# First transfers, shorter calls on GpSimd and VectorE, and a new order in a fused decoder layer

### Which function is being tuned?

```python
XBC = silu(einsum('hoc,bthc->btho', W_XBC, x) + b_XBC)      # X 16, Bm 64, Cm 64
logA = einsum('hoc,bthc->btho', W_logA, x)[..., 0] + b_logA
cum = cumsum(logA)                                           # over the tokens
A_ss = where(causal, exp(cum_i - cum_j), 0)
Y = einsum('bhij,bjhc->bihc', A_ss * einsum('bihn,bjhn->bhij', Cm, Bm), X)
x = layernorm(x + ((gate * Y) @ W_out.T + b_out))
x = layernorm(x + attention(x, ctx) @ proj_w + proj_b)       # 16 heads, softmax over 77
x = layernorm(x + relu(x @ W1 + b1) @ W2 + b2)
```

### What was edited?

- The first weights (`wtc`) and then x tile 4 are issued from ScalarE's queue. The token bias rows are SyncE's first transfers, the other bias rows a pair of their own (`load_rows2`) behind `wb`. The bias tile is cleared by GpSimd, in two parts, instead of by VectorE in one.
- GpSimd's adds of the residual and its weight subtractions (`x_resid`, `w1_lo`, `w2_lo`) are in four calls each, instead of one, two and two. `w2_hi` on ScalarE comes earlier, and so do the `w2_lo` calls.
- VectorE's helpers `y_out`, `norm_stats`, `o_norm` and `hidden` are split in two or three, so that other calls can stand between their parts; the operations are the same.
- TensorE starts with 8 fills instead of 12, and has single fills between its first calls.
- The lists of all five queues are in a new order, with new PSUM banks. The first list below, TensorE's, is cut after its opening.

```diff
-            fill(0, 12)
+            fill(0, 8)
             tok(4, 0, 2)
+            fill(4, 1)
             tok(0, 4, 6)
+            fill(0, 1)
             tok(1, 0, 2)
-            tok(2, 4, 6)
-            bc(0, 0, 0, 2)
-            keys(4)
-            tok(3, 0, 6)
-            fill(5, 1)
-            tok(5, 2, 4)
-            tok(6, 0, 6)
-            values(2)
-            cum(0, 3)
-            gate(0, 4)
-            bc(0, 1, 0, 6)
+            fill(4, 1)
+            cum(0, 4)
+            tok(2, 0, 6)
+            bc(0, 0, 2, 4)
+            keys(0)
+            tok(3, 6, 2)
+            tok(5, 0, 4)
+            gate(0, 6)
+            values(7)
+            gate(1, 6)
+            tok(6, 0, 2)
+            bc(0, 1, 4, 6)
+            cum(1, 0)
+            cum(2, 1)
             tok(7, 2, 4)
             ecum(0, 0)
-            cum(1, 1)
-            gate(1, 2)
-            cum(2, 3)
-            ecum(1, 1)
...
                 eng.dma_start(wtc[:, :], a["wtc"]).then_inc(ld_wt, DMA)
 
-            def load_rows():
-                act.wait_ge(br_zero, 1)
-                for r in range(2):
-                    eng.dma_start(braw[r:r + 97:32, :], a["brow"]).then_inc(ld_br, DMA)
+            def load_x(t):
+                eng.dma_start(xt[:, t, :, :], a["xt"][t]).then_inc(ld_x[t], DMA)
 
             def silu_table():
...
             start()
-            load_rows()
+            load_x(4)
             silu_table()
             tok(4, 0)
             tok(4, 1)
             tok(0, 0)
             tok(0, 1)
             tok(1, 0)
+            cum_hi(0)
             tok(1, 1)
...
+            query(2)
+            p_soft(1, 0)
+            p_soft(1, 1)
             p_sum(0)
+            w2_hi()
             x1_turn(3)
-            query(2)
-            mx_turn(1)
...
                 eng.memset(ones, 1.0).then_inc(one, 1)
-                eng.memset(braw[0:98, :], 0.0).then_inc(br_zero, 1)
...
             def rows2():
+                dve.wait_ge(ld_br2, 2 * DMA)
                 eng.tensor_copy(brow[0:98, ROW:], braw[0:98, ROW:]).then_inc(br2_top, 1)
...
-            def y_out(n):
+            def y_add(n):
                 yt = yT[:, n % 2, :, :].rearrange("p u t -> p (u t)")
                 dve.wait_ge(y_mm, n + 1)
                 dve.wait_ge(y_dec, n + 1)
                 eng.tensor_tensor(yt, b_y[n][:, 0:256], yt, ALU.add).then_inc(y_sum, 1)
+
+            def y_mul(n):
                 dve.wait_ge(gate_T, n // GT + 1)
                 dve.wait_ge(y_sum, n + 1)
...
-            def norm_stats(k, n, bk, resid, r):
+            def norm_add(k, n, bk, resid, r):
+                eng.tensor_tensor(r, bk[:, 0:D], resid, ALU.add).then_inc(ln_add[k], 1)
+
+            def norm_stats(k, n, r):
                 s_ = st[:, k, n, :]
-                eng.tensor_tensor(r, bk[:, 0:D], resid, ALU.add).then_inc(ln_add[k], 1)
...
+            def rows_zero():
+                eng.memset(braw[0:98, 0:ROW], 0.0).then_inc(br_zero, 1)
+                eng.memset(braw[0:98, ROW:], 0.0).then_inc(br_zero, 1)
...
             def w1_lo(k):
+                k, c = k // 2, slice(512 * (k % 2), 512 * (k % 2) + 512)
                 pool.wait_ge(w1_top, 1)
-                eng.tensor_tensor(w1l[:, k, :], w1r[:, k, :], w1h[:, k, :].bitcast(F), ALU.subtract).then_inc(w1_rest, 1)
+                eng.tensor_tensor(w1l[:, k, c], w1r[:, k, c], w1h[:, k, c].bitcast(F), ALU.subtract).then_inc(w1_rest, 1)
 
             def w2_lo(k):
-                k = slice(4 * k, 4 * k + 4)
+                k = slice(2 * k, 2 * k + 2)
                 pool.wait_ge(w2_top, 1)
                 eng.tensor_tensor(w2l[:, k, :], w2r[:, k, :], w2h[:, k, :].bitcast(F), ALU.subtract).then_inc(w2_rest, 1)
...
-            def x_resid():
+            def x_resid(n):
                 pool.wait_ge(ld_b, DMA)
                 pool.wait_ge(ld_xr, DMA)
-                eng.tensor_tensor(xr[:, :, :], xr[:, :, :], bo.unsqueeze(1).to_broadcast([128, NT, D]), ALU.add).then_inc(x_bias, 1)
+                eng.tensor_tensor(xr[:, n, :], xr[:, n, :], bo, ALU.add).then_inc(x_bias, 1)
...
+            rows_zero()
             tri_mat()
-            zeros2()
+            la_zero()
+            sel_fill()
             zeros()
             rb_fill()
             ind_fill()
-            la_zero()
+            zeros2()
+            la_ones()
             other_mats()
-            la_ones()
+            x_resid(0)
+            x_resid(1)
+            w1_lo(0)
+            w1_lo(1)
             decayed_pre()
             decay(0, 0)
             decay(0, 1)
+            w1_lo(2)
+            w1_lo(3)
             decay(1, 0)
-            x_resid()
             decay(1, 1)
-            w1_lo(0)
+            decay(2, 0)
+            x_resid(2)
             rstd(0, 0)
-            decay(2, 0)
+            rstd(0, 1)
             decay(2, 1)
             decay(3, 0)
-            rstd(0, 1)
-            decay(3, 1)
-            sel_fill()
             x1_bias(0)
+            x_resid(3)
             x1_bias(1)
             rstd(0, 2)
+            decay(3, 1)
+            x1_bias(2)
             rstd(0, 3)
+            w2_lo(3)
+            x1_bias(3)
             rstd(1, 0)
-            w1_lo(1)
-            x1_bias(2)
             rstd(1, 1)
-            x1_bias(3)
             x2_bias(0)
-            x2_bias(1)
+            w2_lo(2)
+            w2_lo(1)
+            w2_lo(0)
             rstd(1, 2)
             rstd(1, 3)
-            w2_lo(0)
-            w2_lo(1)
             rstd(2, 0)
+            x2_bias(1)
             x2_bias(2)
             rstd(2, 1)
+            x2_bias(3)
             rstd(2, 2)
-            x2_bias(3)
             rstd(2, 3)
 
         @block.sync
...
+            def load_rows():
+                sp.wait_ge(br_zero, 1)
+                for r in range(2):
+                    eng.dma_start(braw[r:r + 97:32, 0:ROW], a["brow"][:, 0:ROW]).then_inc(ld_br, DMA)
+
+            def load_rows2():
+                sp.wait_ge(br_zero, 2)
+                for r in range(2):
+                    eng.dma_start(braw[r:r + 97:32, ROW:], a["brow"][:, ROW:]).then_inc(ld_br2, DMA)
...
-            load_x(4)
+            load_rows()
             load_x(0)
             load_x(5)
             load_wb()
+            load_rows2()
...
             load_w1()
+            rows(0)
             load_resid()
-            rows(0)
             rows(1)
```

More of the change, by code:

```diff
@@ L525, in ffn1 @@
                 bk = b_ffn1[g, j] = banks.take(pe, k, 2, (h_top, 4 * g + j + 1), (h_full, 4 * g + j + 1))
-                pe.wait_ge(w1_rest, 2)
+                pe.wait_ge(w1_rest, 4)
                 pe.wait_ge(x2_rest, GT * (g + 1))
@@ L538, in ffn2 @@
                 bk = b_ffn2[n] = banks.take(pe, k, 1, (ln_add[2], n + 1))
-                pe.wait_ge(w2_rest, 2)
+                pe.wait_ge(w2_rest, 4)
                 for m in range(8):
@@ L623, in _ @@
-            state_turn(3, 0)
[L624 to L639, removed]
-            score(1, 4)
-            mx_turn(2, 0)
+            diff(0, 0, 2)
@@ new lines, in _ @@
+            diff(0, 1, 4)
+            bc(1, 0, 0, 6)
+            gmat(0, 0, 2)
+            pre_state(4)
+            ecum(1, 5)
+            cum(3, 0)
+            gmat(0, 1, 2)
+            diff(1, 0, 6)
+            state_turn(0, 4)
+            diff(1, 1, 0)
+            state_in(0, 5)
+            inter(0, 2)
+            y(0, 3)
+            gmat(1, 0, 4)
+            state_turn(1, 0)
+            gmat(1, 1, 6)
+            diff(2, 0, 0)
+            bc(1, 1, 2, 4)
+            diff(2, 1, 0)
@@ new lines, in _ @@
+            inter(1, 6)
+            y(1, 7)
+            out_proj(0, 6)
+            ecum(2, 7)
+            out_proj(1, 2)
+            gmat(2, 0, 3)
+            state_in(1, 2)
+            diff(3, 0, 5)
+            gmat(2, 1, 0)
+            state_turn(2, 2)
+            x1_turn(0, 5)
+            gmat(3, 0, 6)
+            x1_turn(1, 3)
+            query(0, 2)
+            inter(2, 0)
+            y(2, 1)
+            state_in(2, 0)
+            score_max(0, 2)
+            query(1, 0)
+            out_proj(2, 1)
@@ new lines, in _ @@
+            mx_turn(0, 0)
+            diff(3, 1, 2)
+            score_max(1, 4)
+            state_turn(3, 0)
+            ecum(3, 1)
+            gmat(3, 1, 2)
+            score(0, 4)
+            mx_turn(1, 0)
+            x1_turn(2, 1)
+            inter(3, 2)
+            y(3, 3)
+            query(2, 0)
+            score(1, 4)
+            out_proj(3, 0)
+            pv(0, 1)
+            score_max(2, 2)
+            x1_turn(3, 0)
+            pv(1, 6)
+            mx_turn(2, 7)
+            query(3, 0)
@@ L642, in _ @@
+            attn_proj(0, 7)
             score_max(3, 0)
             score(2, 4)
-            attn_proj(0, 0)
+            attn_proj(1, 0)
             mx_turn(3, 1)
[L646 to L651, removed]
-            fill(2, 1)
[L653 to L658, removed]
@@ L659, in _ @@
-            ffn1(0, 2, 4)
```

(179 more changed lines are left out.)

54 lines of the change are left out of this document (9 added, 45 removed).

### Where does the old version spend its time?

The page is one execution under the profiler, slowest core; times in us unless marked ns, Lnnn a source line. Parts: engine busy times, 40 slices in busy tenths (PEclk is TensorE's granted clock), DMA queues, the critical chain, the costliest instruction groups (busy, mean ns, idle before and its releaser), DMA issues.

```text
span 126.8 us, 3551 instructions; the slowest of 8 cores (124.8 to 126.8 us)
## 1 busy us (share of the span) xinstructions
PE 112.0 (88%) x1510; PEld 92.4 (73%) x1510; DVE 74.6 (59%) x172; ACT 68.1 (54%) x117; POOL 44.0 (35%) x61
## 2 busy tenths in 40 slices
PE   6936999998999993999999999699799997999950
PEld 5615969776878881778878879577557997999940
DVE  2013443134424569696798576357779949996581
ACT  0405755599999886536152806646822874970000
POOL 6840000000094598066337010006444395005241
PEclk9995555579999999599999999999999999999998
DMA  3999990005000000000000370000000000000121
GB/s 105 159 271 278 285 353 21 0 0 173 4 6 9 6 5 3 0 0 5 3 5 0 54 282 5 0 5 0 5 0 0 0 5 0 0 3 5 41 82 42
DMA packets 3504, 7.04 MB, mean 56 GB/s; under 512 B 536, under 2 KB 2584, under 8 KB 3232
## 3 DMA queue, kind: packets, MB, share of 16 engines
q1 hardware_dynamic: 3328, 6.58, 17.8%
q10 hardware_dynamic: 160, 0.23, 0.7%
HBM read 6.22 MB, written 0.52 MB: 53 GB/s over the span
## 4 chain that ended last, share of the span: by engine, by line
PE 62%; DVE 17%; ACT 8%; DMA 5%; issue 4%; POOL 2%; ACTq 1%; POOLq 0%; DVEq 0%
PE banks L543 7%; PE banks L374 6%; PE banks L532 6%; DMA b_raw<-in_brow 5%; PE banks L273 5%; PE banks L425 4%; PE banks L327 3%; PE banks L442 3%; PE banks L385 3%; PE banks L512 3%; PE banks L397 2%; DVE bx_main L1027 2%; PE banks L364 2%; DVE y_turned L1000 2%; DVE hidden L1090 2%
## 5 line engine op out<-in xcount | busy, mean ns | idle before, releaser
L1278 POOL TENSOR_TENSOR ln<-ln,w_tok 128x1 f32<-128x1 f32 x12 | 6.9, 574 | 40.0 <-DVE ln L1022 40.0
L532 PE MATMUL banks<-x_turned,w_top 128*128 128x256 f32 x64 | 12.1, 289 | 0.7 <-DVE bx_main L1087 0.7
L719 ACT ACTIVATE decay<-banks 128x1024 f32<-128x1024 f32 x8 | 8.1, 1035 | 7.0 <-PE banks L364 7.0
L751 ACT ACTIVATE bx_prefix<-banks,n_valid 77x1024 f32<-77x1024 f32 x8 | 8.7, 1108 | 5.9 <-PE banks L485 5.9
L543 PE MATMUL banks<-w_top,hidden 128*128 128x256 f32 x64 | 11.8, 283 | 0.0
L1248 POOL TENSOR_TENSOR xd_prefix<-bx_prefix,decay_prefix 128x512 f32<-128x512 f32 x1 | 1.6, 1619 | 27.2 <-ACT decay_prefix L698 27.2
L983 DVE TENSOR_TENSOR decay<-banks,decay 128x1024 f32<-128x1024 f32 x8 | 9.8, 1221 | 2.2 <-POOL decay L1271 1.2
L1271 POOL TENSOR_SCALAR_AFFINE_SELECT decay<-decay 128x1016 f32<-128x1016 f32 x8 | 9.0, 1125 | 5.4 <-ACT decay L719 5.4
L273 PE MATMUL banks<-w_tok,x_turned 32*128 32x178 f32 (+1 forms) x128 | 10.5, 465 | 0.3 <-DVE la L954 0.3
L532 PEld LDWEIGHTS banks<-x_turned,w_top 128*128 128x128 f32 x64 | 10.0, 191 | 0.9 <-issue 0.9
L543 PEld LDWEIGHTS banks<-w_top,hidden 128*128 128x128 f32 x64 | 10.1, 192 | 0.0
(11 more groups left out here) (142 smaller groups left out, 267.4 us busy)
## 6 DMA issues: line engine op xcount, KB each, us to landing
w_raw<-in_w SPq DMA_DIRECT2D x2, 1024.0 KB, 8.4
x_turned<-in_xt SPq DMA_DIRECT2D x8, 128.0 KB, 5.4
w<-in_w SPq DMA_DIRECT2D x1, 768.0 KB, 8.5
kv_w<-in_kvw SPq DMA_DIRECT2D x1, 512.0 KB, 5.9
x_resid<-in_x SPq DMA_DIRECT2D x1, 512.0 KB, 4.1
out<-xd_prefix SPq DMA_DIRECT2D x4, 128.0 KB, 1.7
b<-in_b SPq DMA_DIRECT2D x1, 384.0 KB, 9.3
w_bc<-in_wb SPq DMA_DIRECT2D x1, 256.0 KB, 6.1
```

The costliest lines, as they stand in the source:

```text
L532: last = eng.matmul(bk[:, BANK * i:BANK * i + GW], w[:, kk, 128 * m:128 * m + 128], ut[:, x, g, kk, :], start=kk == x == 0 and w is w1h, s ...
L719: eng.activation(E[:, h % 4, :, :, :].rearrange("p r q t -> p (r q t)"), b_diff[h], ACT.Exp).then_inc(decay_exp, 1)
L751: eng.activation(PT[:, n % 2, 2 * d:2 * d + 2, :, :].rearrange("p q e t -> p (q e t)"), b_s[n][0:S, 2 * BANK * d:2 * BANK * d + 2 * BANK], ...
L1278: eng.tensor_tensor(s_[:, 9:10], s_[:, 8:9], mhalf, ALU.pow).then_inc(ln_rstd[k], 1)
```

### How fast was the old version?

| what | value |
|---|---|
| time, median of 3 runs | 128.8 us (128.33 to 137.2) |
| profiled execution | 128.58 us, span of the slowest core 126.8 us |
| TensorE busy | 112.0 us (88%) |
| VectorE busy | 74.6 us (59%) |
| ScalarE busy | 68.1 us (54%) |
| GpSimd busy | 44.0 us (35%) |
| chain that ended last | TensorE 62%, VectorE 17%, ScalarE 8%, DMA 5%, issue 4%, GpSimd 2% |

### Did it help?

The kernel now needs 2.8% less time.

| | before | changed |
|---|---|---|
| time, median | 128.56 us (4 runs) | 125.06 us (4 runs, 124.35 to 126.69) |
| ratio | 1 | 0.9721, 95% interval 0.9651 to 0.979 |
| span of the cores in the profiled execution | 124.8 to 126.8 us, mean 126.1 | 119.3 to 125.0 us, mean 121.65 |

The kernel is faster by 2.8%, some 3.5 us. The mean core gained more, 4.4 us, but the cores lie further apart, and the slowest one sets the time. Some executions are slower than the rest of the same kernel, and the ratios leave these out while the medians keep them; the profiled execution of the changed kernel, 126.69 us with a late core 4, is one. So its rows are read on core 0, where nothing else is said, and times of stages are means over the eight cores. In the other three executions the mean core took 121.1 to 121.9 us and the slowest 122.6 to 123.4.

The account below looks back on a forecast made before the run. Bound by its opening until about 35 us, then mostly by TensorE, interrupted where VectorE stands still. 4.5 + 3 + 3.5 + 0.7 - 2 = 9.7 us, so 119.1 us from 128.8, range 114.5 to 124.5.

Parts of the forecast that it names:

- the opening, 4.5 us for the bias rows plus 3 us for the clock: Until about 35 us: bias rows issued first land at about 4.5 us, gaining 4.5; TensorE's clock staying up gains 3.
- all that hangs on them 4.5 us earlier: Start of the kernel: with the bias rows at about 4.5 us, everything depending on them was to come 4.5 us earlier.
- strongest way to no gain: Clock falls in the opening anyway, first tiles land later, new order opens gaps where TensorE was full: about 129 us.
- The clock term: TensorE from 10 to 30 us: 19.25 us of work shrink to about 11; worth up to 6 us, counted as 3.
- The stalls, 3.5 us: Three VectorE calls of 2.60, 2.45 and 2.41 us lose half through GpSimd calls halved and partly moved: 3.5 us.
- The third stall: VectorE's 2.41 us call in the feed-forward part, forecast to lose half, within the 3.5 us for three calls.
- the tail: End of the kernel: a bias add of GpSimd leaves it, for 0.7 us.
- The 2 us set against the gain: Deduction of 2 us for ScalarE's w2 copy, now in the attention stage, and TensorE absorbing part of an earlier start.

### Why was the prediction wrong?

It said 119.1 us, in a range of 114.5 to 124.5, and the kernel took 125.06. The direction was right; the sum was 9.7 us, and 3.5 came.

**The main cause of the outcome.** The gain has two parts, and the smaller one is where 7.5 us were forecast. Outside the opening it comes from GpSimd's long calls no longer standing beside VectorE's calls in the chain. Moving three of them in the kernel before, whole and with nothing else changed, gave 2.6 us (125.84 against 128.44, ratio 0.9807), and joining the pieces again at their new places in the changed kernel cost nothing (124.17 us). The new opening alone gave 1.5 us (127.24 against 128.77). That is more than the 3.5 us of the whole, as the rest of the new order loses some again: the changed kernel with the opening of before gained only 1.3 us (127.45 against 128.79). The loss is told below.

**Step that failed: the opening, 4.5 us for the bias rows plus 3 us for the clock.** With the opening alone changed, the kernel gained 1.5 us, not 7.5. The rows themselves came nearly as forecast: VectorE starts to copy them at 4.8 us on the mean core of the changed kernel, 3.5 us earlier than before. The first eviction starts at 7.12 us, 2.8 us earlier than the 9.94 of before. But "all that hangs on them 4.5 us earlier" left out what the early order asks for next. On core 0 TensorE then waited 2.58 us for the mask, until 16.0, and ScalarE 1.28 us for w1, which landed at 23.2. So the opening's end moved by 2.5 us on the mean core, from 34.2 to 31.7. The prediction had named late tiles, new gaps and a falling clock as its strongest way to no gain, and had counted against them only in the 3 us.

**The clock term failed in its form.** It took one clock for all cores. The same projection, 16 matmuls, takes 0.89 us on a core at the full clock of 2.4 GHz and 1.57 on one at 1.2. By this measure (1.4 to 1.6 us) all cores fell to the low level together before, from 12 to 25 us, after waits of 1.5 to 2.7 us for the rows. In the changed kernel each core still falls, at its own time: six of them at about 16 us, behind a wait of 2.1 to 3.2 us for the mask, and one at about 10 us, without that wait. The last, also without it, takes 1.57 us for every projection from 4.8 to 20.0 us; it ends its opening at 34.9 us and sets the time of this execution. The quickest core ends its opening at 30.0 us, and before it was 32.7 to 35.3, so the latest core gained 0.3 us of the mean's 2.5. In the three other executions the slowest core lies 1.3 to 2.1 us above the mean, where it was about 1.0 before. So the spread costs under 1 us there, and most of the miss is on the mean core too. The Trainium skill, "TensorE: Matmul & The Clock Gate", section "What's actually happening", describes the low clock as the resting state that activity releases, by a ratio set by how busy the engine has been. By that rule, a wait taken out of the opening should bring the clock back: with the longest waits moved, five cores ended at about 119 us and three at 124 to 126 (128.06 us in all), and with the waits filled by idle matmuls the time stayed at 0.967 of before. So the trace agrees on the quick cores only, and what makes a core fall in spite of that is left open.

**The stalls, 3.5 us: the right size by luck.** The prediction let three VectorE calls of 2.60, 2.45 and 2.41 us lose half (that is 3.7 us, put as 3.5), by GpSimd calls of half the length, "partly moved to idle stretches". What came is two of the stalls almost in full and next to nothing from the third: the three calls moved whole shortened the middle, from the end of the opening to the second feed-forward product, by 3.5 us on the mean core (74.16 to 70.64). The first two long VectorE calls took 0.42 and 0.81 us there. The lengths did nothing measurable, and a piece can still stall a call: beside three pieces in a row a VectorE call took 1.50 us in place of 0.42.

**The third stall and the tail were worth next to nothing.** The subtraction of 2.41 us in the feed-forward part shrank to 0.70. Yet the stretch that it stands in, from the first matmul of the first feed-forward product to the first of the second, took 11.6 us before and 12.1 after, with a projection of 0.9 us moved into it; that leaves some 0.4 us by estimate. The trace of before had it, in the window from 98 to 108 us (length, TensorE's busy time first):

```profile
98.00:108.00 10.00, 9.29 (x78) 9.11 (x77) 7.94 (x17) 6.77 (x15) 5.96 (x4) 1.00 0.01 2
```

TensorE was busy 9.29 of 10 us, so by this row the stall could return 0.7 us at most, whatever the chain named. Under the new order these calls can cost more: with GpSimd's calls whole and in their old places the stretch took 14.8 us, with a normalisation call of 2.45 us in it.

The last part, from the second feed-forward product to the end, took 17.74 us before and 17.77 after. The bias add of 0.71 us that left the tail had run while TensorE was still at the last tile's matmuls, which the end waited for in any case; without it, "issue" in the chain grew from 1.48 to 2.18 us.

**The 2 us set against the gain: near in size, for another reason.** The middle of the changed kernel is 2.0 us shorter than before, while the three moved calls alone make it 3.5 shorter. So about 1.5 us were lost on the way. The term's own reason, the copy of w2 on ScalarE, shows in no row of the chain. The low clock from 30 to 40 us does go with the loss. The clock there was 1.00 on all eight cores before, and with the three calls moved, and 0.66 to 0.83 on all eight of the changed kernel. The changed kernel with idle matmuls put into two of its waits has both levels: five cores were granted 1.00 there and took 69.8 us for the middle, three were granted 0.60 to 0.67 and took 73.0 to 75.5. So the new order with the clock up is worth 4.4 us in the middle, and the low clock took 2.4 of them back on the mean core of the changed kernel. Why the fills held the clock on five cores and not on three stays open.

### What carries over to other kernels?

List, for each long GpSimd call that reads SBUF, which VectorE calls run beside it, and move it to a stretch where VectorE has only PSUM work or waits; here that took three lines of one queue and gave 2.6 us, and splitting the calls gave nothing measurable. Value a stall by TensorE's idle time around it when TensorE is nearly full, not by its length in the chain. When the first transfer is pulled ahead, look up when the next ones land (here the mask at 16 us and w1 at 23) before counting the whole lead. In a kernel on eight cores forecast the slowest core: a gain that rests on the clock staying up arrives only if all eight keep it.

### What did the runs show of the hardware?

The record of the granted clock can miss a fall. Here are a window and a projection of the changed kernel's core 4:

```profile
15.00:27.00 12.00, 12.00 (x97) 9.61 (x90) 3.83 (x20) 8.12 (x10) 0.00 (x0) 1.00 0.46 159
```

```profile
20.00 1.57 PE L273 MATMUL banks<-w_tok,x_turned 32*128 32x178 f32 x16
```

The record says 1.00, but the projection takes 1.57 us, as it does at a recorded 0.50, and this is the slowest core, at 125.0 us. The kernel with the pieces joined shows it too: on its core 5 the record says 1.00 from 5 to 25 us, and the projection takes 1.57 us four times in it. The length of a known group of matmuls is the safer sign. The same page of the Trainium skill, "TensorE: Matmul & The Clock Gate", section "Seeing it yourself", warns that such records were seen to be unreliable; the rows of core 4 agree (1.00 recorded, 1.57 us for 0.89).

Spread: in the profiled executions the cores of the kernel before end within 2.0 us of each other (124.8 to 126.8), those of the changed kernel within 5.7 (119.3 to 125.0; 2.4 to 4.4 in its other three), and those of the kernel with the keys and the copy of w1 moved later in two groups 5 us apart, with equal work and no traffic between them.
